# Row statistics four units later, x staged in the bias's place, another rotation of the slab buffers, and the copies of the means at the end of a ScalarE turn

### What does this kernel compute?

```python
xn = layernorm(x)
K, Q, V = xn @ Wk.T, xn @ Wq.T, xn @ Wv.T
scores = Q @ K.T / sqrt(2048), causal
attn = round(softmax(scores) @ V, 4 decimals)
# fake_quant(a, axis): round(a / s) * s with s = max|a| / 127 along the axis
y = relu(fake_quant(xn, rows) @ fake_quant(kernel, columns) + fake_quant(bias))
ffn = fake_quant(y, rows)
out = x + attn + ffn
```

### What does the change do?

Eight edits, all of which leave the arithmetic as it is:

1. `SQ_AT` is now 22, 24, ... 52: squares(0) stands four units later, then every row tile two units after the last one.
2. `NXS` has four buffers. Pieces 0 to 3 use the two old places, pieces 4 to 15 two new ones at 120 and 122 KB, where the bias `BQB` is loaded later. row_sums(16) waits only for the stores of pieces 0 to 3. The bias is loaded after the last slab instead of after the second.
3. `FB` ends in 2, 3, 1, 2 instead of 2, 1, 3, 1: slabs 12 to 15 go into other buffers.
4. The reloads of `NK` stand in another order, slabs 8 and 9 last.
5. `NXB` of tiles 4 to 7 is loaded ahead of the first subtraction on POOL instead of behind it.
6. In the FFN, ACT copies the means at the end of turn 4n instead of in turn 4n + 1.
7. The transpose of the reciprocal deviations stands after unit (14, 3) instead of (13, 1), and its copy on ACT a turn later.
8. In pass 0, PE waits for two blocks of weights at a time, not four (`s_w0b`).

```diff
-SQ_AT = [18, 20, 22, 24] + [29 + 2 * t for t in range(12)]
+SQ_AT = [22 + 2 * t for t in range(16)]
-FB = [2, 3, 0, 1] * 3 + [2, 1, 3, 1]
+FB = [2, 3, 0, 1] * 3 + [2, 3, 1, 2]
-        NXS = [at(f"NXS{i}", 192 + 2 * i, [4, 512], I8) for i in range(2)]
+        NXS = [at(f"NXS{i}", o, [4, 512], I8) for i, o in enumerate((192, 194, 120, 122))]
...
                     elif c % 4 == 0:
-                        p.wait_ge(s_w0[c // 4], 48)
+                        p.wait_ge(s_w0[c // 4], 32)
+                    elif c % 4 == 2:
+                        p.wait_ge(s_w0b[c // 4], 16)
...
-                    if k == 1 and i == 13:
+                    if k == 3 and i == 14:
                         p.wait_ge(s_rc, 1)
...
                     if tt == 16:
                         for j in range(2):
-                            a.wait_ge(s_nxst[j], 128)
+                            a.wait_ge(s_xst[j], 128)
+                            a.wait_ge(s_nxst[j], 32)
...
                         row_norm(20 + i - 1)
-                    if i < 16 and i % 4 == 1:
-                        n = i // 4
-                        a.wait_ge(s_mob, n + 1)
...
-                        a.activation(MUO[n % 2], bank(7), AF.Copy).then_inc(s_muo, 1)
-                    if i == 14:
+                    if i == 15:
...
                         row_sums(20 + i)
+                    if i < 16 and i % 4 == 0:
+                        n = i // 4
+                        a.wait_ge(s_mob, n + 1)
...
+                        a.activation(MUO[n % 2], bank(7), AF.Copy).then_inc(s_muo, 1)
...
+                    if z == 4:
+                        v.wait_ge(s_m, 64)
                     v.wait_ge(s_xm, z + 1)
-                    v.tensor_tensor(NXS[z % 2], x, al, op=ALU.mult).then_inc(s_nx, 1)
+                    v.tensor_tensor(NXS[z % 2 + (2 if z >= 4 else 0)], x, al, op=ALU.mult).then_inc(s_nx, 1)
...
-                        g.wait_ge(s_nk, 13 if z < 10 else 15)
+                        g.wait_ge(s_nk, 16 if z < 10 else 14)
...
-                    if z == 12:
-                        for y in (0, 1, 2, 8):
-                            nk_load(y)
-                    if z == 13:
-                        for y in (3, 4, 5, 9):
-                            nk_load(y)
-                    if z == 14:
-                        for y in (6, 7, 10, 11):
-                            nk_load(y)
+                    for y in {11: (0,), 12: (1, 2, 3), 13: (4, 5, 6), 14: (7, 10, 11), 15: (8, 9)}.get(z, ()):
+                        nk_load(y)
+                for h in range(2):
+                    nxb_load(1, h)
...
-                    if m in (1, 5, 9):
+                    if m in (5, 9):
...
                 def bias_load():
-                    sp.wait_ge(s_m, 64)
+                    for j in range(2):
+                        sp.wait_ge(s_nxst[j], 128)
...
-                    if z == 1:
-                        bias_load()
+                bias_load()
```

More of the change, by code:

```diff
@@ L241, in build_nc @@
         s_w0, s_w1, s_wq, s_fl = sems("w0_loaded", 4), sems("wk1_loaded", 2), sems("wq_loaded", 8), sems("fk_loaded", 4)
+        s_w0b = sems("w0_second_loaded", 4)
         s_h0, s_c0d, s_c0a = sems("first_weights_loaded", 3), sem("first_cast_by_vector"), sem("first_cast_by_scalar")
@@ L624, in _ @@
                         row_sums(20 + i)
+                    if i < 16 and i % 4 == 0:
+                        n = i // 4
+                        a.wait_ge(s_mob, n + 1)
+                        if n >= 2:
+                            a.wait_ge(s_xo, 4 * (n - 1))
+                        if n == 0:
+                            a.wait_ge(s_q, 64)
+                        a.activation(MUO[n % 2], bank(7), AF.Copy).then_inc(s_muo, 1)
                 ny_store(15)
@@ L962, in _ @@
                                 in_=wq0[:, 4 * j:4 * j + 4, :].rearrange("p c e -> p (c e)")).then_inc(s_w0[j], 16)
-                    for c in (4 * j, 4 * j + 2):
+                    for c, s_c in ((4 * j, s_w0[j]), (4 * j + 2, s_w0b[j])):
                         g.dma_start(out=WK[:, 0, c:c + 2, :].rearrange("p c e -> p (c e)"),
-                                    in_=wk[0][:, c:c + 2, :].rearrange("p c e -> p (c e)")).then_inc(s_w0[j], 16)
+                                    in_=wk[0][:, c:c + 2, :].rearrange("p c e -> p (c e)")).then_inc(s_c, 16)
                 for q in range(1, 4):
@@ L976, in xt_store @@
                     g.wait_ge(s_nx, x + 1)
-                    g.dma_start(out=nxT_d[n][:, 4 * pc:4 * pc + 4, :], in_=NXS[x % 2]).then_inc(s_nxst[x % 2], 16)
+                    g.dma_start(out=nxT_d[n][:, 4 * pc:4 * pc + 4, :], in_=NXS[x % 2 + (2 if x >= 4 else 0)]).then_inc(s_nxst[x % 2], 16)
                     if pc == 3:
```

### Where does the old version spend its time?

How to read it: one execution, slowest core, us unless ns; L and a number is a source line. 1 busy time by engine, 2 the same in 40 slices (tenths; PEclk the granted TensorE clock), 3 DMA queues, 4 the chain that set the end, 5 groups by cost and what they waited for, 6 DMA issues and landing times.

```text
span 1514.8 us, 18543 instructions; the slowest of 8 cores (1490.9 to 1514.8 us)
## 1 busy us (share of the span) xinstructions
PE 1405.0 (93%) x6830; PEld 671.5 (44%) x6945; DVE 633.4 (42%) x822; ACT 541.2 (36%) x603; POOL 147.4 (10%) x136
## 2 busy tenths in 40 slices
PE   4998999999997597999697899999999999999998
PEld 2343444454543243444343454554455444444443
DVE  0044875676753334676363424323422111052333
ACT  0144773445556614765120220310032100243333
POOL 3000001011010106435330000000000000000000
PEclk9999999999998898999899999999999999999999
DMA  9997788988975739789659924785467998469642
GB/s 187 166 218 194 210 230 231 273 275 253 272 222 187 261 103 312 242 288 315 213 185 295 319 101 158 227 255 195 172 214 231 325 326 294 153 171 322 237 159 84
DMA packets 94680, 343.82 MB, mean 227 GB/s; under 512 B 7776, under 2 KB 49024, under 8 KB 69376
## 3 DMA queue, kind: packets, MB, share of 16 engines
q1 hardware_dynamic: 33552, 248.72, 51.6%
q0 software_dynamic: 13888, 56.14, 14.5%
q10 hardware_dynamic: 47152, 37.77, 8.0%
HBM read 269.75 MB, written 78.66 MB: 230 GB/s over the span
## 4 chain that ended last, share of the span: by engine, by line
PE 76%; DMA 14%; ACT 4%; DVE 3%; issue 2%; POOL 0%; ACTq 0%; DVEq 0%; SPq 0%; POOLq 0%
PE pspool L477 15%; PE pspool L424 14%; PE pspool L448 14%; PE pspool L332 11%; PE pspool L352 11%; PE pspool L376 9%; DMA ny_d<-NYS 5%; DMA WK<-wk 3%; DMA xn_d<-XN 2%; DMA NK<-nk_d 1%; ACT NKS L557 1%; ACT XN L523 1%; PE pspool L399 1%; DMA FR<-fker 1%; DMA QBo<-q_d 1%
## 5 line engine op out<-in xcount | busy, mean ns | idle before, releaser
L352 PE MATMUL pspool<-XC,M 128*128 128x512 bf16 x1002 | 227.6, 383 | 1.2
L477 PE MATMUL pspool<-WV,PXB 128*128 128x512 bf16 x1003 | 220.1, 379 | 2.0 <-ACT PXS L658 0.9
L332 PE MATMUL pspool<-WK,WQ 128*128 128x512 bf16 x878 | 194.5, 381 | 9.0 <-ACT M L534 8.0
L424 PE MATMUL pspool<-KR,QBe 128*128 128x512 bf16 (+1 forms) x909 | 189.5, 368 | 1.9 <-DMA KR<-xcT_d 0.9
L477 PEld LDWEIGHTS pspool<-WV,PXB 128*128 128x128 bf16 x1024 | 100.1, 98 | 121.9 <-issue 1.3
L352 PEld LDWEIGHTS pspool<-XC,M 128*128 128x128 bf16 x1024 | 101.1, 99 | 117.4 <-issue 5.5
L448 PE MATMUL pspool<-PTb,XR 128*128 128x512 bf16 (+3 forms) x752 | 146.2, 352 | 0.7
L332 PEld LDWEIGHTS pspool<-WK,WQ 128*128 128x128 bf16 x896 | 87.9, 98 | 115.2 <-issue 11.1
L424 PEld LDWEIGHTS pspool<-KR,QBe 128*128 128x128 bf16 x928 | 90.7, 98 | 100.3 <-issue 1.3
L638 ACT ACTIVATE PB<-SRall,TMP,SQ 128x1024 bf16<-128x1024 f32 (+3 forms) x40 | 44.4, 1109 | 203.7 <-DVE TMP L880 190.8
L658 ACT ACTIVATE PXS<-pspool 128x512 bf16<-128x512 f32 x64 | 38.1, 595 | 208.7 <-PE pspool L448 179.6
(11 more groups left out here) (123 smaller groups left out, 1410.4 us busy)
## 6 DMA issues: line engine op xcount, KB each, us to landing
KR<-xcT_d SPq DMA_DIRECT2D x20, 2048.0 KB, 12.1
RG<-xo SPq DMA_DIRECT2D x16, 1024.0 KB, 8.4
xn_d<-XN ACTq DMA_DIRECT2D x32, 512.0 KB, 10.0
RG<-xoT SPq DMA_DIRECT2D x16, 1024.0 KB, 8.7
FR<-fker SPq DMA_DIRECT2D x16, 1024.0 KB, 13.3
RG<-xe SPq DMA_DIRECT2D x16, 1024.0 KB, 7.9
RG<-xeT SPq DMA_DIRECT2D x16, 1024.0 KB, 14.1
WS<-wv SPq DMA_DIRECT2D x16, 1024.0 KB, 16.4
```

Source lines behind the costliest of these rows:

```text
L332: i = p.matmul(bank(b), w, WK[:, h, c, 512 * n:512 * n + 512], start=(c == 0), stop=(c == 15))
L352: i = p.matmul(bank(b), Mt[k // 8][:, k % 8, c, :], XC[n % 2][:, c, :], start=(c == 0), stop=(c == 15))
L424: i = p.matmul(o, QB[g][:, c, 128 * t:128 * t + 128], mv, start=(c == 0), stop=(c == 15))
L477: j = p.matmul(bank(x % 8), PXB[g % 2][:, c, 128 * t:128 * t + 128], WV[:, k, c, :], start=(c == 0), stop=(c == 15))
```

### How long did it take before?

| | us |
|---|---|
| median of 3 runs | 1514.73 |
| lowest | 1510.51 |
| the profiled execution | 1516.35 |
| its span on the slowest core (core 4) | 1514.8 |
| spans of the 8 cores | 1490.9 to 1514.8 |
| PE busy on core 4 | 1405.0 (93%) |
| Q, the FFN and the scores start on core 4 at | 258.6, 515.3, 780.7 |

### What was predicted before the run?

PE was taken as the bound, on slowest core 4, with waits as time to win. Terms 3.5 + 8.6 + 18.7 + 6 + 12 + 13 = 61.8 off 1514.8 gave 1453; with 6 for the slowest core, 1459, rounded to 1460 us (range 1448 to 1484).

### Faster or slower?

New time over old: 0.9751, so faster.

The changed kernel takes 1474.62 us (median of 4 runs, 1471.49 to 1478.73) where the one before takes 1512.37 beside it (median of 3): the ratio is 0.9751, with an interval of 0.9712 to 0.979. It gains 38 us; some 55 were forecast (1514.73 to 1460). Some runs of a kernel are longer because the cores of one die are granted a lower clock (0.81 to 0.83 instead of 0.99 in one of experiment 2), and all times, medians and ratios here leave such runs out.

What follows compares the result with a forecast made beforehand.

Steps and rivals of the forecast that it cites:

- signs that the prediction named: Profile after: L275 at most 1 us, L332 2, NK 7, FFN start 8; L298 under 3; NXB1b, L384 gone; no KR.
- Edit 8, 3.5 us: Pass 0: waiting for two weight blocks leaves 16 matmuls instead of 32 after the last load; 3.5 us, between 0 and 4.
- Edit 1, 8.6: M: later squares let PE outlive ACT's wait for the first XN store; 6.7 + 1.9 = 8.6 us, 5 if it lands later.
- drains when the weights of the second half have come: M: the first XN store, though issued later, lands again at about 131 us, so ACT waits 4 us and PE none.
- Edits 2 and 3, 18.7: Q: PE's transpose waits of 10.1 and 6.2 go, 20.1 us, less 1.4 at the FFN's start; 18.7, at worst 10.
- Edit 4, 6: FFN start: reordered slab reloads cut PE's 7.0 wait for NK, leaving 3 us; worth 6 us, from -4 to 9.
- The bound of -4: Lower end for the NK reload order: slabs 8 and 9 take 16 us behind the other loads.
- Edits 5 and 6, 12: First half of FFN: NXB wait goes, first NYS store takes 14 us instead of 26.9; 12.9 cut to 12, from 0 to 13.
- Edit 7, 13: Second half of FFN: the 12.3 wait at L384 goes, 14.2 won, less late keys; 13 us, from 5 to 14.
- which swallows it: Scores: the second key block comes 2 to 6 us late, most of it hidden by the 8.7 wait for QBo.
- the third rival: Scores: late keys are not swallowed and the stores at unit 48 grow; 8 to 14 us more, 1471; chance 0.06.
- The slowest core, 6 above core 4: Whole kernel: 6 us added to core 4's 1453 for chance DMA waits on the slowest of eight, a span of 1459.

Runs made afterwards that it cites:

- experiment 2: The changed kernel with ACT's copy of means(3) moved ahead of relu(11): 1463.11 us on the first chip (0.9733), 1459.57 on the third (0.9702).
- experiment 3: The changed kernel, NXB load and means copies back in old places: 1470.73 us (first chip); also with copy of means(3) ahead of relu(11): 1470.81 (third chip).
- experiments 1: The changed kernel with the transpose of the deviations back after unit (13, 1): 1475.28 us on the first chip, ratio 0.9819.

### Why was the prediction partly right?

Of the signs that the prediction named, the waits at L275, L384 and NXB1b are gone, and the wait at the start of the FFN is 5.2. Three came out the other way: KR shows at L427; NK waits over 7 on five cores; L298's 3 is passed on three cores (up to 5.6), though not on core 4. The L332 wait over 2 that shows on core 4 (2.8) stands at the end of pass 0, and not in the part of M that edit 1 is about.

- **Edit 8, 3.5 us.** Measured 4.7 on core 4, 2.7 in the mean. It was not undone by itself, and part of it is waited out at the start of unit 8, the 2.8 above.
- **Edit 1, 8.6.** Right: 8.4 on core 4, 8.9 in the mean, and 10.7 more when it is undone. That the store "drains when the weights of the second half have come" was the step that carried it; landing was put at 131, it was 126.7, so ACT waited 0.6 and not 4. The later end of the statistics, priced at nothing, shows on core 0: at the end of M, PE waits 2.7 there at L288, the spread of the own means, for DVE.
- **Edits 2 and 3, 18.7.** Right in size: 19.5 and 17.5, with the 5.2 at the FFN's start put at 5.4. Their shares were left open; the rotation bears 12.3, the staging 1.5 beside it.
- **Edit 4, 6.** Wrong: 0.1 on core 4 (7.0 and 6.9), and NK's mean rose from 5.2 to 8.0. The step that failed is "slabs 8 and 9 [...] I take 3 us of wait in all". Slab 7 as the first of three was taken to be safe, yet it is issued at the FFN's start just as before and lands 17.0 us later (482.5 to 499.5 on core 4), needed 10 after the start. The 16 us for such a load had been read, and laid on slabs 8 and 9 alone. The bound of -4 had held this case.
- **Edits 5 and 6, 12.** Right: the store's 26.9 became 10.8 (14 assumed), and experiment 3 gives 13.6 for the FFN and 11.2 for the slowest core. The 2.6 us worked out beside it come from what the Trainium skill, DMA: Bandwidth & Descriptors, section "Anatomy of one DMA", gives for DMAs issued on GpSimd; this store is issued on ACT, and the prediction rightly went by the trace. Not seen was a spread of the cores: L299 waits 0 on core 4, 5.6 on core 0.
- **Edit 7, 13.** The wait went, and 12.2 come with early keys (experiments 1 and 2). The step that failed is "which swallows it". The key load was put 2.4 us behind the start of the scores and stood 8.0 behind: the copy came 20.0 ahead of the scores where 14.2 less than 37.8 had been reckoned, 23.6, and POOL's four subtractions and their stores took 2 us more. And QBo, which was to cover the rest, is issued in the same queue behind the keys, so what delays them delays it. The sum allowed some 1 us for it; the scores grew by 7.9 on core 4 and by 10.4 on core 0. This is the third rival, given 0.06, with the time it had (1471) near the measured 1474.6.
- **The slowest core, 6 above core 4.** It is 16.4 above. Core 0 has what core 4 was spared: 4.5 in M, 9.7 in the FFN, 1.7 in the scores. Since core 4's waits of 12.3 and 10.3 were among the worst of eight, taking its gain as that of the slowest counted chance waits as gains of the edits. Before, the slowest stood 13.8 above the mean, after it 9.2. And core 2, put at 1448, took 1466.9: its scores grew by 17.8.

Added up for core 0: -0.7 in pass 0, +4.7 in M, -0.8 in Q, +12.4 in the FFN and +8.6 in the scores make the 24.2 between 1453.0 and 1477.2; 6 of them were allowed for, 18.2 are the miss in the profiled execution, which is itself 4.1 above the median of the runs. With the late keys taken away (experiment 2) the kernel takes 1459.6 on the third chip, at the forecast; but there the kernel before is 9.5 us quicker too. By its two ratios it would take 1467 to 1472 beside the result, an estimate, and NK, which still waits 7.9 in it, is some 6 of what is then missing.

### What carries over to other kernels?

When a wait of the bounding engine is taken away, look for the engine that worked in it: here GpSimd made the keys while TensorE stood at the transpose, and the price came back in a stage that no edit touched. A wait that is to hide another must not stand behind it in one queue. And a gain forecast from the slowest core is a gain over its bad luck too: read each wait on all cores, and take the edit's worth from the mean.

### What was not expected of the hardware?

A slab of 512 KB took 5.7 us to land in a group of three with no row tile load issued beside it, and 19.0 with three 1 MB loads issued ahead of it on another queue and a fourth behind; one XN store of the same stretch took 26.4 against 6.4. A store issued 14.7 us earlier landed no earlier (128.3 against 126.7). And holding traffic back at one place moved the wait to the next slab until the whole group was covered. What stays open: why NYS stores still take 27.9 to 34.0 us at the most on every core, near the end of the FFN, where q1 alone has 78.8% of the engines' time (core 0, 690 to 712 us), and whether moving QBe or the first keys, loaded just there, would end it. That was not tried.
